# Expert-weight conversions moved from the V stage to the attention stage, and the V and Q weights loaded in pieces

## The chip, the cores and the metric

The kernel runs on one Trainium2 chip, on all 8 cores. Each core computes one of the 8 batch entries from the same weights, and no core waits for another. The metric is device time in microseconds (us) of the slowest core; lower is better. "Rows" below are lines of one profiled execution, taken on the slowest core (core 7).

## The reference, cut to what matters

One layer with attention and a mixture-of-experts feed-forward side by side. Here S = 4096, D = 1024, 16 routed experts of width 256 (two are used per token), two shared experts of width 512.

```python
xn = _layernorm(x)
# attention
xq = einsum('bsd,ed->bse', xn, wq); xk = ... wk; xv = ... wv
xq, xk = apply_rotary(xq, cos, sin), apply_rotary(xk, cos, sin)
attn = softmax(einsum('bqd,bkd->bqk', xq, xk) / sqrt(D))
att = einsum('bsd,ed->bse', einsum('bqk,bkd->bqd', attn, xv), wo)
# experts
probs = softmax(xn @ router_w); weights, indices = top_k(probs, 2)   # normalised
ffn = shared(xn, wg_s, wu_s, wd_s) + sum_e comb[:, e] * (silu(xn @ wg_r[e]) * (xn @ wu_r[e])) @ wd_r[e]
return x + att + ffn
```

## The kernel before

The program is written out by hand as a list of operations for each engine (class `Plan`); every engine runs its own list strictly in order, and semaphores join the lists. All weights come as float32 from device memory. A DMA from the queue of GpSimd (POOL) converts to bfloat16 on its way; the queue of SyncE (SP) carries plain copies. `gload` issues a list of copies on the POOL queue under one of four semaphores in turn, and waits, before its first copy, for the load that used the same semaphore four loads earlier: at most four loads are in flight. `yd` does the same on the SP queue with eight semaphores and one copy each.

There are four stages, and between them `new_phase` makes every engine wait for everything issued so far, DMAs of all queues included.

1. `phase_b1`: layer norm, transposition, the K projection and its rotation. The normalised and transposed input goes to device memory as eight tiles `xn_sp`, 1 MB each.
2. `phase_b2`, the V stage: eight tiles of 512 tokens. For each tile the SP queue loads `c_xnt` (two buffers), TensorE computes, for each 128 tokens, the two halves h of V (eight matmuls each, waiting for the whole of `wvT`), and ScalarE copies each result into `Vs`. At its start the stage issues, on the POOL queue, the load of `wvT` and behind it 32 conversions: for each of the 16 experts `wgu_d` to `wgu_bf` (2 MB read, 1 MB written) and `wdr_d` to `wdr_bf` (half of that), from device memory to device memory. Nothing in the stage reads them.
3. `phase_d`, attention, with eight query tiles `qt` of 512 queries. Its POOL loads are `wqT`, the router weights `rws` and the two halves of `woT`. For each `qt`: router matmuls; then eight projections j, each of eight matmuls with 128 columns of `wqT`, and behind each a rotation (`rope_step`) that needs one pair of table pieces `d_ct`, `d_stl` (256 KB each, two buffers, SP queue). TensorE's list has projection j+1 ahead of the swap matmul of rotation j. Then four blocks `s4` of 128 queries: scores, exponentials, transpositions, the product with V, the output projection, two stores of 128 KB each to `attn_sp` (SP queue), and the router's arithmetic on VectorE. The SP list has, after the eight table pairs of a `qt`, the load of the next `d_xnt`, then the eight stores, and then the table pairs of the next `qt`.
4. `phase_f`, the experts, over eight tiles. Here alone `wgu_bf` and `wdr_bf` are read; the loads wait for `tok_conv`, the state of the four POOL semaphores after the last conversion.

Of the kernel before, what the change touches and what calls it, by code (L numbers as in the profile page):

```python
# [17 lines left out]
D = 1024  # L18
NCH = 8
NE = 16  # L20
# [8 lines left out]
NYS, NAS, NGS = 8, 4, 4  # L29
# [101 lines left out]
class Builder:  # L131
# [330 lines left out]
    def phase_b2(self):  # L462
        P, S = self.P, self.S
        self.new_phase()
        wvT = self.sb("c_wvT", [128, NCH * D], BF16)
        xnt_b = [self.sb("c_xnt%d" % i, [128, NCH * 512], BF16)
                 for i in range(2)]

        tok_wv = self.gload([(wvT[:, :], self.wT_d["wvT"])])
        for e in range(NE):  # L470
            self.gload([(self.wgu_bf[e], self.wgu_d[e])])
            self.gload([(self.wdr_bf[e], self.wdr_d[e])])
        self.tok_conv = [self.P.tok("dG%d" % i) for i in range(NGS)]

        for tt in range(self.NTT):
            xnt = xnt_b[tt % 2]
            bxt = self.B("c_xnt%d" % (tt % 2))
            if tt == 0:
                tldx = self.yd(xnt[:, :], self.xnsp_d[tt, :, :],
                               waits=self.tok_xnsp + bxt.begin())  # L480
                bxt.wrote(tldx)
            else:
                tldx = self._cxn_next
            if tt + 1 < self.NTT:
                bxt2 = self.B("c_xnt%d" % ((tt + 1) % 2))
                self._cxn_next = self.yd(xnt_b[(tt + 1) % 2][:, :],
                                         self.xnsp_d[tt + 1, :, :],
                                         waits=self.tok_xnsp + bxt2.begin())
                bxt2.wrote(self._cxn_next)
            for s4 in range(4):  # L490
                kc = tt * 4 + s4
                q0 = s4 * 128
                for h in range(2):
                    bank = h
                    tpv = self.mm_group(
                        bank, self.pb[bank][:, :],
                        [(xnt[:, c * 512 + q0:c * 512 + q0 + 128],
                          wvT[:, c * D + h * 512:c * D + h * 512 + 512])
                         for c in range(NCH)],
                        waits=bxt.rd() + [tok_wv])  # L500
                    bxt.read(self.mark("T", tpv))
                    tev = P.op("S", "copy",
                               self.Vs[:, kc * D + h * 512:kc * D + h * 512 + 512],
                               self.pb[bank][:, :], waits=self.pbf[bank].rd(),
                               inc="S")
                    self.bank_read(bank, self.mark("S", tev))
                    self.B("Vs").wrote(self.mark("S", tev))


    def phase_d(self):  # L510
# [3 lines left out]
        wqT = self.sb("d_wqT", [128, NCH * D], BF16)  # L514
        woTh = [self.sb("d_woTh%d" % h, [128, NCH * 512], BF16)
                for h in range(2)]
# [9 lines left out]
        rws = self.sb("d_rws", [128, NCH * NE], BF16)  # L526
# [15 lines left out]
        self._at_toks = []  # L542
        qraw = sc2[:, 0:512]
        qswp = sc2[:, 512:1024]
        tok_wq = self.gload([(wqT[:, :], self.wT_d["wqT"]),
                             (rws[:, :], self.rw_d)])
        tok_wo = [self.gload([(woTh[h][:, :], self.woT_d[h])])
                  for h in range(2)]
        t0m = P.op("V", "memset", nmp[:, :], 0.0, inc="V")
        self.B("d_nmp").wrote(self.mark("V", t0m))  # L550
        self._rt_v_last = None
# [27 lines left out]
        for qt in range(self.NTT):  # L579
            bxt = self.B("d_xnt")  # L580
            if qt == 0:
                tldx = self.yd(xnt[:, :], self.xnsp_d[qt, :, :],
                               waits=self.tok_xnsp + bxt.begin())
# [3 lines left out]
            for s4 in range(4):  # L587
                q0 = s4 * 128
                trt = self.mm_group(
                    s4, self.pb[s4][:, 0:NE],  # L590
                    [(xnt[:, c * 512 + q0:c * 512 + q0 + 128],
                      rws[:, c * NE:(c + 1) * NE]) for c in range(NCH)],
                    waits=bxt.rd() + [tok_wq])
                bxt.read(self.mark("T", trt))
                tlg = P.op("V", "tensor_copy",
                           lg4[:, s4 * NE:(s4 + 1) * NE],
                           self.pb[s4][:, 0:NE],
                           waits=self.pbf[s4].rd() + [self._rt_s_prev[s4]],
                           inc="V")
                self.bank_read(s4, self.mark("V", tlg))  # L600
# [4 lines left out]
            for j in range(NCH):  # L605
                pcs = j % 2
                bct, bst = self.B("d_ct%d" % pcs), self.B("d_stl%d" % pcs)
                tc1 = self.yd(ct[pcs][:, :],
                              self.ctab_d[qt, :, j * 512:(j + 1) * 512],
                              waits=bct.begin())  # L610
                bct.wrote(tc1)
                tc2 = self.yd(st[pcs][:, :],
                              self.stab_d[qt, :, j * 512:(j + 1) * 512],
                              waits=bst.begin())
                bst.wrote(tc2)
                bank = 6 + (j % 2)
                tproj = self.mm_group(
                    bank, self.pb[bank][:, :],
                    [(wqT[:, c * D + j * 128:c * D + j * 128 + 128],
                      xnt[:, c * 512:(c + 1) * 512]) for c in range(NCH)],  # L620
                    waits=bxt.rd() + [tok_wq])
                bxt.read(self.mark("T", tproj))
                if pend is not None:
                    qfm_w[pend[0]] = self.rope_step(*pend[1:], dst_w=wq0)
                pend = (j, bank, qraw, qswp, ct[pcs], st[pcs],
                        "d_sc2", "d_sc2", "d_ct%d" % pcs,
                        "d_stl%d" % pcs, 4 + (j % 2),
                        qfm, j * 512, "d_qfm")
# [4 lines left out]
            if qt + 1 < self.NTT:  # L633
                self._dxn_next = self.yd(xnt[:, :], self.xnsp_d[qt + 1, :, :],
                                         waits=self.tok_xnsp + bxt.begin())
                bxt.wrote(self._dxn_next)
            for s4 in range(4):
# [6 lines left out]
                for hf in range(2):  # L644
# [3 lines left out]
                    for j in range(NCH):  # L648
                        for kb in range(NKB):
# [6 lines left out]
                            elif kb == 0:  # L656
# [6 lines left out]
                                waits=w,  # L663
# [6 lines left out]
                    for kb in range(NKB):  # L670
# [6 lines left out]
                                   waits=[tks[kb]] + bnp.rd() + wP + wlp +  # L677
# [7 lines left out]
                def vop(meth, *a, waits=(), **kw):  # L685
# [5 lines left out]
                          waits=[exp_tok[0], exp_tok[1]])  # L691
# [9 lines left out]
                          waits=[self.mark("S", tln)] +  # L701
# [9 lines left out]
                for step in range(self.NKC + LAG):  # L711
                    kc = step - LAG
                    if kc >= 0:
                        slot = kc % 4
                        for h in range(2):
# [5 lines left out]
                                waits=([ptv_tok[kc]] + ogrp[h] +  # L721
                                       self.B("Vs").rd()) if kc == 0 else
# [3 lines left out]
                    if kc_t < self.NKC:  # L726
# [3 lines left out]
                            waits=[exp_tok[0] if kc_t < self.NKC // 2  # L730
                                   else exp_tok[1]])
# [5 lines left out]
                                    waits=self.pbf[bk].rd(),  # L737
# [8 lines left out]
                for h in range(2):  # L746
# [3 lines left out]
                               waits=self.pbf[2 + h].rd() + wO +  # L750
# [7 lines left out]
                for c in range(NCH):  # L758
                    bk = c % 2
                    tmm = self.transpose(bk, Ot[:, c * 128:c * 128 + 128],  # L760
                                         waits=bO.rd())
# [4 lines left out]
                              waits=self.pbf[bk].rd() + self._wOT, inc="V")  # L766
                    self.bank_read(bk, self.mark("V", tv))
                    bOT.wrote(self.mark("V", tv))
                for h in range(2):
# [8 lines left out]
                         for c in range(NCH)],  # L778
                        waits=bOT.rd() + [tok_wo[h]])
# [3 lines left out]
                               waits=self.pbf[bank].rd() + wat, inc="V")  # L783
# [10 lines left out]
                if len(self._cb_pend) >= 1:  # L794
# [6 lines left out]
                            waits=[tnm2, self._rt_v_last], inc="S")  # L801
# [466 lines left out]
```

How the kernel before makes its waits and increments, by code:

```python
    def replay(self, eng_name, eng, sems):  # L93
        for meth, args, kw, waits, incs, drain in self.ops[eng_name]:
            if drain:
                eng.drain()
            for s, v in waits:
                eng.wait_ge(sems[s], v)
            if meth == "_wait_only":
                continue
            inst = getattr(eng, meth)(*args, **kw)
            for s, amt in incs:
                inst = inst.then_inc(sems[s], amt)
```

## Time and profile before

| what | us |
|---|---|
| median of 4 runs | 4758.37 |
| lowest and highest of them | 4293.66, 4811.59 |
| the profiled execution, whole | 4298.08 |
| its span on the slowest core | 4296.5 |
| spans of the 8 cores | 4267.0 to 4296.5 |

Busy shares of the span are PE 82%, DVE 34%, ACT 14%, POOL 1%. These are means over four stages with different limits, so they are read by stage: the start and end of a stage from the order of time, what an engine waited for from the table of waits, and the load on the DMA engines from the table of queues in a window. The stage borders on the slowest core are: V stage from 394 us, attention from 665 us, experts from about 2470 us.

### The profile page before, as it was taken

The numbers are of one execution on the slowest core, as the hardware profiler recorded it, in microseconds if no ns is written. First come the engines' busy times: TensorE is split into PE (matmuls) and PEld (weight loads), VectorE is DVE, ScalarE is ACT, GpSimd is POOL, SyncE is SP. The second block draws the span as 40 slices with busy tenths as digits, with TensorE's granted clock in tenths as the row PEclk, the third lists the DMA queues.
The fourth block names the chain that finished last, engine by engine and source line by source line (L and its number), as shares of the span: only waits on it lengthen the run. The fifth ranks groups of instructions, "written<-read, shape, count | busy, mean of one in ns | idle before, by whom it ended". The sixth has DMA issues, their size and how long they took to land.

```text
span 4296.5 us, 49534 instructions; the slowest of 8 cores (4267.0 to 4296.5 us)
## 1 busy us (share of the span) xinstructions
PE 3506.2 (82%) x15904; PEld 1521.5 (35%) x15904; DVE 1472.1 (34%) x3681; ACT 609.3 (14%) x1507; POOL 22.5 (1%) x48
## 2 busy tenths in 40 slices
PE   4665553878787878788787759999999999999999
PEld 1222221333333333333333324444444444444443
DVE  4664002433434343434344323232323232323131
ACT  3332111111111111111111101010101010101010
POOL 0000000000000000000000000000000000000000
PEclk8777777988998999888899879999999999999999
DMA  5556995010101010100000064444444343435242
GB/s 143 155 163 162 128 131 118 6 55 6 55 6 55 6 45 16 40 21 30 28 23 27 8 168 142 142 144 140 147 137 157 129 166 123 171 115 180 94 171 89
DMA packets 110219, 412.59 MB, mean 96 GB/s; under 512 B 13312, under 2 KB 21760, under 8 KB 87312
## 3 DMA queue, kind: packets, MB, share of 16 engines
q1 hardware_dynamic: 105808, 361.15, 25.3%
q0 software_dynamic: 3008, 39.88, 7.2%
q10 hardware_dynamic: 1152, 8.39, 0.5%
q8 instruction: 135, 2.21, 0.2%
q14 instruction: 116, 0.95, 0.1%
HBM read 415.57 MB, written 58.85 MB: 110 GB/s over the span
## 4 chain that ended last, share of the span: by engine, by line
PE 69%; DMA 13%; DVE 8%; issue 6%; ACT 4%; DVEq 0%; SPq 0%; ACTq 0%; POOL 0%; POOLq 0%
PE pb L101 69%; DMA wdr_bf<-wdr 6%; DMA f_wd<-wdr_bf 3%; DVE d_sc L101 3%; DMA b_x<-x 2%; ACT d_P L101 2%; DVE b_st L101 1%; DVE d_OT L101 1%; DMA f_xnt<-xn_sp 1%; ACT d_sc L101 1%; DVE d_qfm L101 1%; DMA f_wgu<-wgu_bf 1%; DMA c_wvT<-wvT 1%; DMA d_rws<-rw 1%; DVEq L98 0%
## 5 line engine op out<-in xcount | busy, mean ns | idle before, releaser
L101 PE MATMUL pb<-f_xnt,f_wgu 128*128 128x512 bf16 x4096 | 908.2, 380 | 43.5 <-DMA f_xnt<-xn_sp 41.0
L101 PE MATMUL pb<-Vs,d_PT 128*128 128x512 bf16 x2048 | 553.4, 408 | 93.8 <-DVE d_PT L101 93.8
L101 PEld LDWEIGHTS pb<-f_xnt,f_wgu 128*128 128x128 bf16 x4096 | 391.7, 98 | 529.8 <-issue 76.2
L101 PE MATMUL pb<-f_wd,f_h 128*128 128x512 bf16 x2048 | 461.3, 383 | 36.6 <-DMA f_wd<-wdr_bf 22.5
L101 PE MATMUL pb<-Kfm,d_qfm 128*128 128x512 bf16 x2048 | 461.3, 387 | 12.0 <-ACT d_cbt L101 12.0
L101 DVE SCALAR_TENSOR_TENSOR f_uu<-pb,f_cb 128x512 bf16<-128x512 f32 x256 | 177.0, 691 | 577.7 <-PE pb L101 577.7
L101 DVE CAST d_PT<-pb 128x128 bf16<-128x128 f32 x1024 | 289.7, 291 | 235.2 <-PE pb L101 235.2
L101 ACT ACTIVATE f_sg<-pb 128x512 bf16<-128x512 f32 x256 | 152.9, 597 | 1317.4 <-PE pb L101 1074.7
L101 PEld LDWEIGHTS pb<-f_wd,f_h 128*128 128x128 bf16 x2048 | 195.0, 98 | 302.9 <-issue 90.1
L101 PEld LDWEIGHTS pb<-Kfm,d_qfm 128*128 128x128 bf16 x2048 | 202.1, 99 | 261.9 <-issue 34.2
L101 PEld LDWEIGHTS pb<-Vs,d_PT 128*128 128x128 bf16 x2048 | 172.6, 104 | 244.6 <-issue 130.0
L101 PE MATMUL pb<-identS,d_P 128*128 128x128 bf16 x1024 | 229.7, 229 | 22.9 <-ACT d_P L101 22.9
L101 DVE TENSOR_TENSOR f_acc<-pb,f_x 128x512 f32<-128x512 f32 x64 | 43.9, 687 | 536.4 <-PE pb L101 509.8
L101 PE MATMUL pb<-c_wvT,c_xnt 128*128 128x512 bf16 x512 | 127.9, 417 | 118.4 <-DMA c_xnt<-xn_sp 90.4
L101 ACT ACTIVATE d_P<-pb,d_nmp 128x512 bf16<-128x512 f32 x256 | 172.5, 686 | 316.4 <-PE pb L101 316.3
L101 PE MATMUL pb<-d_woTh,d_OT 128*128 128x512 bf16 x512 | 177.0, 521 | 17.6 <-DVE d_OT L101 17.6
L101 PE MATMUL pb<-b_xnt,b_wkT 128*128 128x512 bf16 x512 | 166.8, 488 | 4.1 <-ACT b_xnt L101 4.1
L101 PEld LDWEIGHTS pb<-identS,d_P 128*128 128x128 bf16 x1024 | 106.1, 104 | 164.2 <-issue 66.2
L101 DVE TENSOR_REDUCE d_la<-d_lp 128x1 f32<-128x8 f32 x32 | 5.2, 161 | 390.3 <-ACT d_P L101 390.3
L101 PE MATMUL pb<-d_xnt,d_wqT 128*128 128x512 bf16 x512 | 132.7, 409 | 0.0
L101 PE MATMUL pb<-d_sc,pswapS 128*128 128x512 bf16 x64 | 27.3, 426 | 119.1 <-ACT d_sc L101 119.1
L101 PEld LDWEIGHTS pb<-c_wvT,c_xnt 128*128 128x128 bf16 x512 | 53.6, 106 | 192.6 <-issue 143.2
(87 smaller groups left out, 2309.4 us busy)
## 6 DMA issues: line engine op xcount, KB each, us to landing
f_wgu<-wgu_bf SPq DMA_DIRECT2D x128, 1024.0 KB, 5.0
f_wd<-wdr_bf SPq DMA_DIRECT2D x128, 512.0 KB, 3.4
b_x<-x SPq DMA_DIRECT2D x32, 512.0 KB, 5.2
b_ct<-ctab SPq DMA_DIRECT2D x64, 256.0 KB, 2.9
b_stl<-stab SPq DMA_DIRECT2D x64, 256.0 KB, 3.8
wgu_bf<-wgu POOLq DMA_DIRECT2D x16, 1024.0 KB, 31.5
d_ct<-ctab SPq DMA_DIRECT2D x64, 256.0 KB, 2.8
d_stl<-stab SPq DMA_DIRECT2D x64, 256.0 KB, 3.1
```

What stands on the lines that cost most here:

```text
L101: inst = getattr(eng, meth)(*args, **kw)
```

## The change

In the V stage `wvT` is loaded as two halves, each by eight copies of 512 columns, and the first half's matmuls wait for the first half alone. In the attention stage the router weights are loaded first, under a semaphore of their own; `wqT` follows as eight loads j, each by eight copies of 128 columns, and projection j waits for load j alone. The 32 conversions are taken from the V stage and stand on the POOL queue behind the loads of `woT`. No arithmetic is changed.

```diff
@@ phase_b2
-        tok_wv = self.gload([(wvT[:, :], self.wT_d["wvT"])])
-        for e in range(NE):
-            self.gload([(self.wgu_bf[e], self.wgu_d[e])])
-            self.gload([(self.wdr_bf[e], self.wdr_d[e])])
-        self.tok_conv = [self.P.tok("dG%d" % i) for i in range(NGS)]
+        tok_wv = [self.gload([(wvT[:, c * D + h * 512:c * D + h * 512 + 512],
+                               self.wT_d["wvT"][:, c * D + h * 512:
+                                                c * D + h * 512 + 512])
+                              for c in range(NCH)]) for h in range(2)]
...
-                        waits=bxt.rd() + [tok_wv])
+                        waits=bxt.rd() + [tok_wv[h]])
@@ phase_d
-        tok_wq = self.gload([(wqT[:, :], self.wT_d["wqT"]),
-                             (rws[:, :], self.rw_d)])
+        tok_rws = self.gload([(rws[:, :], self.rw_d)])
+        tok_wqj = [self.gload(
+            [(wqT[:, c * D + j * 128:c * D + j * 128 + 128],
+              self.wT_d["wqT"][:, c * D + j * 128:c * D + j * 128 + 128])
+             for c in range(NCH)]) for j in range(NCH)]
         tok_wo = [self.gload([(woTh[h][:, :], self.woT_d[h])])
                   for h in range(2)]
+        for e in range(NE):
+            self.gload([(self.wgu_bf[e], self.wgu_d[e])])
+            self.gload([(self.wdr_bf[e], self.wdr_d[e])])
+        self.tok_conv = [self.P.tok("dG%d" % i) for i in range(NGS)]
...
-                    waits=bxt.rd() + [tok_wq])
+                    waits=bxt.rd() + [tok_rws])
...
-                    waits=bxt.rd() + [tok_wq])
+                    waits=bxt.rd() + [tok_wqj[j]])
```

## Rows read from the trace of the kernel before

**Rows 1.** The page's part 4: the chain that ended last, by line.

```profile
PE pb L101 69%; DMA wdr_bf<-wdr 6%; DMA f_wd<-wdr_bf 3%; DVE d_sc L101 3%; DMA b_x<-x 2%; ACT d_P L101 2%; DVE b_st L101 1%; DVE d_OT L101 1%; DMA f_xnt<-xn_sp 1%; ACT d_sc L101 1%; DVE d_qfm L101 1%; DMA f_wgu<-wgu_bf 1%; DMA c_wvT<-wvT 1%; DMA d_rws<-rw 1%; DVEq L98 0%
```

**Rows 2.** Waits, whole span: who waited for whom, us in total, times, longest.

```profile
DVE d_nmp L101 <- DMA wdr_bf<-wdr: 270.9, 1, 270.9
...
PE pb L101 <- DMA c_xnt<-xn_sp: 90.4, 6, 25.1
...
PE pb L101 <- DMA d_rws<-rw: 52.1, 1, 52.1
...
PE pb L101 <- DMA c_wvT<-wvT: 27.9, 1, 27.9
```

**Rows 3.** Order of time, PE, 385 to 800: start, us, operation, [idle before].

```profile
419.45 30.69 PE L101 MATMUL pb<-c_wvT,c_xnt 128*128 128x512 bf16 x128 [27.92 <-DMA c_wvT<-wvT]
475.25 16.29 PE L101 MATMUL pb<-c_wvT,c_xnt 128*128 128x512 bf16 x64 [25.11 <-DMA c_xnt<-xn_sp]
...
620.96 16.82 PE L101 MATMUL pb<-c_wvT,c_xnt 128*128 128x512 bf16 x64 [16.36 <-DMA c_xnt<-xn_sp]
...
725.07 15.99 PE L101 MATMUL pb<-Kfm,d_qfm 128*128 128x512 bf16 x64
```

**Rows 4.** Order of time, POOL queue, 385 to 800.

```profile
395.53 0.53 POOL L101 DMA_DIRECT2D c_wvT<-wvT  x1 [393.31 <-issue]
...
621.53 0.50 POOL L101 DMA_DIRECT2D wgu_bf<-wgu  x1 [10.32 <-DMA wgu_bf<-wgu]
...
635.52 0.50 POOL L101 DMA_DIRECT2D wgu_bf<-wgu  x1 [9.21 <-DMA wgu_bf<-wgu]
640.15 0.49 POOL L101 DMA_DIRECT2D wdr_bf<-wdr  x1 [4.14 <-DMA wdr_bf<-wdr]
665.46 0.56 POOL L101 DMA_DIRECT2D d_wqT<-wqT  x1 [24.82 <-DMA wdr_bf<-wdr]
666.02 0.54 POOL L101 DMA_DIRECT2D d_rws<-rw  x1
666.54 1.08 POOL L101 DMA_DIRECT2D d_woTh<-woT  x2
```

**Rows 5.** DMA queues, 420 to 663: packets, MB, share of 16 engines' time.

```profile
q0 software_dynamic: 1251, 24.64, 88.3%
q1 hardware_dynamic: 864, 6.29, 10.5%
```

**Rows 6.** Order of time, ACT, V stage, two of 64 copies.

```profile
426.06 0.59 ACT L101 CAST Vs<-pb 128x512 bf16<-128x512 f32 x1 [2.36 <-PE pb L101]
427.79 0.59 ACT L101 CAST Vs<-pb 128x512 bf16<-128x512 f32 x1 [1.14 <-PE pb L101]
```

**Rows 7.** Windows: us; PE, PEld, DVE, ACT, POOL busy; PEclk, DMA share, GB/s.

```profile
419.40:425.40 6.00, 5.95 (x15) 2.14 (x16) 0.00 (x0) 0.59 (x1) 0.49 (x1) 0.50 0.80 87
425.40:450.10 24.70, 24.70 (x115) 11.05 (x113) 0.00 (x0) 8.20 (x14) 1.58 (x4) 1.00 1.01 117
```

**Rows 8.** Order of time, 385 to 700: the last VectorE operation before the V stage.

```profile
393.70 0.43 DVE L101 TENSOR_TENSOR Kfm<-b_kt,b_kswp 128x512 bf16<-128x512 bf16 x1
```

**Rows 9.** DMA queues, 663 to 724: the POOL queue while `wqT`, `rws`, `woT` load.

```profile
q0 software_dynamic: 589, 4.23, 40.8%
```

**Rows 10.** DMA queues: the SP queue, 912 to 948 (tables), then 725 to 912 (stores).

```profile
q1 hardware_dynamic: 2592, 4.46, 40.7%
...
q1 hardware_dynamic: 912, 1.08, 1.6%
```

**Rows 11.** DMA issues, whole span: count, KB each, median us to landing.

```profile
identS<-ident SPq DMA_DIRECT2D x1, 32.0 KB, 3.0
```

**Rows 12.** Order of time, 905 to 950: end of query tile 0, start of tile 1.

```profile
911.58 2.05 SPq L101 DMA_DIRECT2D attn_sp<-d_at  x2
...
919.73 0.69 DVE L101 TENSOR_TENSOR d_qfm<-d_sc,d_ct 128x512 bf16<-128x512 bf16 x1 [0.17 <-DVE d_sc L101]
```

**Rows 13.** Order of time, 770 to 820: VectorE's idle time inside a block `s4`.

```profile
788.65 0.16 DVE L101 TENSOR_REDUCE d_la<-d_lp 128x1 f32<-128x8 f32 x1 [10.50 <-ACT d_P L101]
```

## The prediction

> **What bounds the kernel now.** I read the chain first [rows 1]: TensorE carries 69% of the span, but one DMA line that no arithmetic of its stage needs, the conversions into `wdr_bf`, carries 6%. The waits say where: VectorE waits once, for 270.9 us, for a conversion, and TensorE for the same stretch in pieces, 90.4 for `c_xnt`, 27.9 for `wvT`, 52.1 for `rws` [rows 2]. Order of time then gives the V stage: POOL issues `wvT` at 395.53, TensorE starts at 419.45 and ends at 620.96 + 16.82 = 637.78, the last conversion lands at 665.46, and only then may `wqT` be issued [rows 3, 4]. So the stage is set by the DMA engines, not by TensorE. The queues show it: the POOL queue held the 16 engines for 88.3% of 420 to 663 and the SP queue for 10.5% [rows 5].
>
> The same two rows tell how the queues share. A POOL packet lasts 0.883 x 243 x 16 / 1251 = 2.74 us, an SP packet 0.105 x 243 x 16 / 864 = 0.47. Six tiles took 864 packets, 9 per engine and tile. If they go in turn, one and one, a tile needs 9 x (2.74 + 0.47) = 28.9 us. From 475.25 to 620.96 five tiles took 145.7 us, 29.1 each [rows 3]. So beside conversions an SP load moves at one packet per POOL packet, whatever its size.
>
> **The V stage without conversions.** The load of `wvT` landed at 419.45 with one tile's 9 packets between; its packets get smaller now, so the second tile's 9 x 0.47 = 4.2 us come between too, and I take the second half as landing at 424 (419 if not, 428 if short rows cost as much again). The first half lets TensorE do 8 matmuls earlier, 1.7 us of work, and then it waits again. Then 63 of 64 groups remain, at 1.73 us each, the spacing of ScalarE's copies [rows 6]: 109 us. The first 6.0 us of a start ran at granted clock 0.50, which is 1.2 GHz, with 15 matmuls in 5.95 us, and the 115 behind them at 1.00 in 24.70, 0.215 each [rows 7]: a start costs 5.95 - 15 x 0.215 = 2.7. Tiles no longer wait, since a load alone needs 4.2 us and a tile computes 13.8. End: 424 + 109 + 2.7 = 535.7. Last copy 0.6, then the step to the next stage, which took 395.53 - 394.13 = 1.4 before [rows 4, 8]: `rws` is issued at T0 = 537.7 instead of 665.46, **127.8 us earlier**.
>
> **Q and output weights.** `rws` is itself a copy of 128 x 128 elements, the shape of a `wqT` piece, and its issue took 0.54 us [rows 4]. So 65 such issues take 35.1 us, to 572.8. Their data: the old loads used 0.408 x 61 x 16 / 16 = 24.9 us of engine time for 4.23 MB [rows 9], half of it `wqT`. The pieces are 9 x 64 = 576 packets per engine; the nearest rows are tables, 0.407 x 36 x 16 / 2592 = 0.09 us per packet of 2 KB, and stores, 0.016 x 187 x 16 / 912 = 0.05 [rows 10]. That bounds them between 12.4 (bytes alone) and 52 us; I take 0.06, 35 us, level with the issue; the upper end adds 17. The semaphores bind only four loads back, 32 pieces. The two `woT` issues (1.08) and their 12.4 us of data, with 1.6 for the last table pair (18 packets), end at 587.9. Projection j waits only for its own piece, so scores of tile 0 start near T0 + 50 = 588 (725.07 before [rows 3]); this date will turn out not to matter.
>
> **The conversions, moved.** They queue behind `woT`. Sixteen pairs cost 14.0 us each by the spacing 621.53 to 635.52, 12.7 by (665.46 - 640.15) / 2 [rows 4], and 13.7 by 2.74 x 1251 x (25.17 / 24.64) / 16 / 16; I take 13.5, so 216 us, with 203 and 224 as ends. Between them go the next `d_xnt` (4.2) and the stores (64 packets, 3.4). They end at 587.9 + 216 + 7.6 = 811.5.
>
> Query tile 0 itself needs nothing from these engines: 588 plus the 187 us from 725.07 to 912 gives 775. Its two stores per block are 18 packets, 18 x 2.8 = 50 us beside conversions, against a block of 46.7, so stores run late by a few us per block; VectorE, which waits for them, has 10.5 us free in each block [rows 13], and all of tile 0 may slip 35 us before it counts.
>
> What is late next is query tile 1. Behind the last stores [rows 12] the SP list issues its first table pair near 775, with 18 store packets and 18 table packets in line at 2.8 us each; conversions last until 811.5, so the pair lands only when they have ended, the 36 packets left then taking at most 0.09 each: 811.5 + 3.2 = 814.7. Before, the first product with the table ran at 919.73 [rows 12]. From there on the two programs are the same, rotation by rotation. The gain is 919.73 - 814.7 = **105.0 us**: 127.8 from the V stage, about 9 from earlier scores, less about 32 in which tile 1 waits for tables. Moving the conversions thus gives back the V stage's idle time and pays a quarter of it again.
>
> Against the profiled execution's own 4298.08 us (span 4296.5) this gives **4193 us**. That execution lies at the low end of the four runs; the median 4758.37 is 10% higher, with three runs from 4724, and the sum is for an execution like the profiled one.
>
> **Rivals.**
>
> A. *Tables are not held up.* If SP packets were served ahead, tile 1 would start at 775 and the whole lead of scores, 725.07 - 588 = 137, would stay: 4161. Against it stands the pace of `c_xnt`, 29.1 us per tile where turns give 28.9. Chance 0.12.
>
> B. *Pieces cost twice their issue*, 1.08 us, on GpSimd or on the DMA engines: 65 x 0.54 = 35 us later conversions, 4228. For it: no row shows many short rows with conversion in a sequence. Against it: `rws` took 0.54 with the next issue right behind. Chance 0.18.
>
> C. *Pieces go one at a time.* This ends on the other side. A 32 KB load with short rows took 3.0 us to land [rows 11]. If each piece waited for the one before, 65 x (3.0 - 0.54) = 160 us for Q, and 16 x 3.0 = 48 instead of 28.5 for V, 19.5: 4193 + 180 = 4373, slower than before. It decides from 2.1 us per piece (65 x 1.56 + 16 x 2.1 - 28.5 = 106), and is over 2% slower from 3.2. Against it: `wqT`, `rws` and `woT` were issued 0.5 us apart without waiting [rows 4]. Chance 0.06. The Trainium skill speaks for it: "DMA: Bandwidth & Descriptors", sections "Anatomy of one DMA" and "Rules for kernel authors", gives a DMA about 2.0 us plus bytes over 436 GB/s, and wants small transfers joined, since under 64 KB they are mostly overhead. By it alone, as an estimate, a piece is 2.15 us and the change comes out even, near 4304; how much of that overlaps in flight no row of before shows.
>
> The change does do what it says, since the barrier waits for the semaphores the conversions used. The remaining 0.04 is for tile 0 slipping by more than 35 us.
>
> **How the numbers follow.** The forecast case has 0.60, with its own range 4176 to 4218 (pairs -13 or +8, pieces +17, landing of `wvT` -5 or +4). Taking in A below and B above gives 4150 to 4250, which leaves out C, the rest, and the far ends. About 2% is what a measurement of this kernel can tell from no change, and 2% below 4298 is 4212. Faster by more: four fifths of the forecast case and A, 0.60. Within 2%: the rest of it, B, most of C: 0.36. Slower by more: 0.04.
>
> **What would show it.** In the profile after: the V stage's matmuls in one run ending near 536, without waits for `c_xnt`; `rws` issued near 538; the last `wqT` piece issued near 573, with 0.54 us between pieces; the last conversion landing near 811; scores of tile 0 from about 588 to 775; VectorE or TensorE waiting some 30 to 45 us for `d_ct` or `d_stl` at the start of query tile 1, and nowhere later; all later tiles as before. It is wrong if the pieces take longer than their issue, if table pairs land within a few us during conversions, or if tile 0's blocks stretch well beyond 47 us.

## The result and the profile after

The changed kernel is faster by a little over one per cent: the ratio of its time to that of the kernel before is 0.9881, with a 95% interval of 0.9856 to 0.9905. The profiled execution took 4240.38 us, with a span of 4238.8 on the slowest core (core 0), against 4298.08 and 4296.5 before. The forecast was 4193, a gain of 105 us; about half of it came. The medians of all executions, 4584.7 after and 4413.14 before, can't be compared, since they mix in executions in which the cores of a die run at a lower clock; the ratio leaves those out.

I read after by the views of before. The chain of work that ended last, by line, has lost the 6% of `wdr_bf` that stood in it [rows 1], but `d_stl`, a table of the rotation, is new in it:

```profile
PE pb L101 70%; DMA f_wd<-wdr_bf 3%; DVE d_sc L101 2%; DMA b_x<-x 2%; ACT d_P L101 2%; DVE b_st L101 1%; DVE d_OT L101 1%; DMA d_stl<-stab 1%; DMA f_xnt<-xn_sp 1%; ACT d_sc L101 1%; DMA f_wgu<-wgu_bf 1%; DVE d_qfm L101 1%; DVEq L98 1%; DVE b_kswp L101 0%
```

In place of the 270.9 us of [rows 2], VectorE now waits 133.7 us for ScalarE's last copy of the V stage. The waits for tables and stores below it are new; before has none of them in this part. The table is for 533 to 900 us, the attention stage up to the first blocks of query tile 1 (who waited for whom, us in total, times, longest):

```profile
DVE d_nmp L101 <- ACT Vs L101: 133.7, 1, 133.7
...
DVE d_sc L101 <- DMA d_stl<-stab: 48.3, 3, 26.0
...
PE pb L101 <- DVE d_qfm L101: 41.2, 1, 41.2
...
DVE d_at L101 <- DMA attn_sp<-d_at: 28.8, 2, 15.1
DVE d_qfm L101 <- DMA d_ct<-ctab: 25.4, 2, 20.0
```

VectorE waits for tables, TensorE waits for VectorE's rotation, and later VectorE waits for stores.

TensorE in order of time shows where (start, us, operation, [idle before]), beside [rows 3]:

```profile
418.07 3.52 PE L101 MATMUL pb<-c_wvT,c_xnt 128*128 128x512 bf16 x8 [20.51 <-DMA c_wvT<-wvT]
423.36 108.94 PE L101 MATMUL pb<-c_wvT,c_xnt 128*128 128x512 bf16 x494 [1.77 <-DMA c_wvT<-wvT]
...
611.88 8.23 PE L101 MATMUL pb<-Kfm,d_qfm 128*128 128x512 bf16 x28
...
661.34 8.91 PE L101 MATMUL pb<-Kfm,d_qfm 128*128 128x512 bf16 x35 [41.23 <-DVE d_qfm L101]
```

The V stage is one run of matmuls without a gap. The first scores of query tile 0, one run of 15.99 us before, are torn in two, and 41.23 us lie between the parts. They end at 670.25, which for a run of 15.99 us would be a start at 654.3; this is the date I use for them below.

POOL's queue for the same time, beside [rows 4]:

```profile
401.56 8.44 POOL L101 DMA_DIRECT2D c_wvT<-wvT  x16 [399.33 <-issue]
534.12 0.53 POOL L101 DMA_DIRECT2D d_rws<-rw  x1 [124.13 <-issue]
534.64 33.76 POOL L101 DMA_DIRECT2D d_wqT<-wqT  x64
567.84 1.62 POOL L101 DMA_DIRECT2D d_woTh<-woT  x2
568.88 1.08 POOL L101 DMA_DIRECT2D wgu_bf<-wgu  x1
...
614.32 0.49 POOL L101 DMA_DIRECT2D wdr_bf<-wdr  x1 [3.78 <-DMA wdr_bf<-wdr]
...
809.95 0.49 POOL L101 DMA_DIRECT2D wdr_bf<-wdr  x1 [5.54 <-DMA wdr_bf<-wdr]
```

And the two engines that meet there: SP's last table loads of query tile 0, then the rotations on VectorE that use them:

```profile
570.58 0.33 SPq L101 DMA_DIRECT2D d_ct<-ctab  x1
571.18 1.56 SPq L101 DMA_DIRECT2D d_stl<-stab  x1
574.63 0.33 SPq L101 DMA_DIRECT2D d_ct<-ctab  x1
576.85 0.33 SPq L101 DMA_DIRECT2D d_stl<-stab  x1
...
858.60 0.38 SPq L101 DMA_DIRECT2D d_ct<-ctab  x1
```

```profile
587.96 0.69 DVE L101 TENSOR_TENSOR d_qfm<-d_sc,d_ct 128x512 bf16<-128x512 bf16 x1 [5.46 <-DMA d_ct<-ctab]
609.46 0.69 DVE L101 TENSOR_TENSOR d_sc<-d_sc,d_stl 128x512 bf16<-128x512 bf16 x1 [20.81 <-DMA d_stl<-stab]
632.92 0.69 DVE L101 TENSOR_TENSOR d_qfm<-d_sc,d_ct 128x512 bf16<-128x512 bf16 x1 [19.96 <-DMA d_ct<-ctab]
659.60 0.69 DVE L101 TENSOR_TENSOR d_sc<-d_sc,d_stl 128x512 bf16<-128x512 bf16 x1 [25.99 <-DMA d_stl<-stab]
...
864.61 0.69 DVE L101 TENSOR_TENSOR d_qfm<-d_sc,d_ct 128x512 bf16<-128x512 bf16 x1 [0.17 <-DVE d_sc L101]
```

These four loads, 256 KB each, were issued within 6.3 us, just behind `woT` (567.84) and the first conversion (568.88). They landed one after the other, 21.5, 23.5 and 26.7 us apart. A load is 9 packets on each engine; 9 turns at 2.8 us (2.74 for a POOL packet by [rows 5], 0.09 for a table's by [rows 10]) are 25 us. So the last two of the eight table pairs of tile 0 needed 89 us, from 570.6 to 659.6, and the scores of tile 0 waited for all eight. The first product of tile 1 (864.61) waited for no table.

The account from 395.53 (start of the V stage before) to the first table product of tile 1, which was at 919.73 [rows 12]. For before, "`rws` issue" is the stage's first POOL issue, 665.46, which there is that of `wqT`:

| stretch | before | after | difference | forecast |
|---|---|---|---|---|
| `wvT` issued (stage 1, unchanged) | 395.53 | 401.56 | +6.0 | 0 |
| V stage, `wvT` issue to `rws` issue | 269.9 | 132.6 | -137.4 | -127.8 |
| `rws` issue to scores of tile 0 | 59.6 | 120.1 | +60.5 | -9.3 |
| scores to first table product of tile 1 | 194.7 | 210.4 | +15.7 | +32 |
| sum | | | -55.1 | -105 |

The span is 57.7 us shorter, so this is nearly all of it. The 6.0 us in the untouched stage 1 is a difference between cores and executions: `wvT` was issued between 390.9 and 398.6 us in the kernels below.

### The profile page after: what moved, and what is told of

Read it like the earlier page. It is cut to its first block, busy times and chain, and to the rows that moved or that the text cites. A ratio compares the mean times of both kernels' runs of the same rounds, so it can differ in the third digit from the quotient of the medians.

```text
span 4238.8 us, 49316 instructions; the slowest of 8 cores (4192.3 to 4238.8 us)
## 1 busy us (share of the span) xinstructions
PE 3477.0 (82%) x15593; PEld 1520.7 (36%) x15904; DVE 1470.8 (35%) x3681; ACT 608.5 (14%) x1507; POOL 63.6 (2%) x126
## 4 chain that ended last, share of the span: by engine, by line
PE 70%; DMA 9%; DVE 8%; issue 6%; ACT 4%; another core or an unknown queue 2%; DVEq 1%; POOL 0%; SPq 0%; ACTq 0%; POOLq 0%
PE pb L101 70%; DMA f_wd<-wdr_bf 3%; DVE d_sc L101 2%; DMA b_x<-x 2%; ACT d_P L101 2%; DVE b_st L101 1%; DVE d_OT L101 1%; DMA d_stl<-stab 1%; DMA f_xnt<-xn_sp 1%; ACT d_sc L101 1%; DMA f_wgu<-wgu_bf 1%; DVE d_qfm L101 1%; DVEq L98 1%; DVE b_kswp L101 0%
## 5 line engine op out<-in xcount | busy, mean ns | idle before, releaser
L101 PE MATMUL pb<-Vs,d_PT 128*128 128x512 bf16 x1992 | 544.1, 407 | 97.2 <-DVE d_PT L101 93.5
L101 PE MATMUL pb<-c_wvT,c_xnt 128*128 128x512 bf16 x502 | 111.9, 383 | 22.8 <-DMA c_wvT<-wvT 22.3
L101 PE MATMUL pb<-f_xnt,f_wgs 128*128 128x512 bf16 x504 | 119.9, 379 | 0.4
```

The source lines that it names most:

```text
L101: inst = getattr(eng, meth)(*args, **kw)
```

## The experiments

Three theories stood at first. **T** (turns): table pairs 6 and 7 of tile 0 were issued while `woT` and conversions stood in the POOL queue, and each of their packets waited out a packet of those. **P** (pieces): the 80 small copies cost time on the DMA engines or on GpSimd. **L** (load): the conversions slow everything beside them by the bytes they move, however these are cut. The forecast's own case, scores of tile 0 on time and only tile 1 waiting, needs the change without T's event.

### Conversions released by tile 0's last rotation

The conversions are taken from behind `woT` and stand, in the list, behind the last `rope_step` of tile 0, whose result the first of them waits for.

```diff
-        for e in range(NE):
-            self.gload([(self.wgu_bf[e], self.wgu_d[e])])
-            self.gload([(self.wdr_bf[e], self.wdr_d[e])])
...
+            if qt == 0:
+                for e in range(NE):
+                    self.gload([(self.wgu_bf[e], self.wgu_d[e])],
+                               waits=[qfm_w[NCH - 1]] if e == 0 else ())
+                    self.gload([(self.wdr_bf[e], self.wdr_d[e])])
...
```

> The changed kernel, but the first conversion waits until the last rotation of query tile 0 is done. Theory T (turns): in the changed kernel the table pairs 6 and 7 of tile 0 stood in turns with woT and conversion packets, tile 0 began 70 us late and ended after the conversions. Here no table load of tile 0 meets a conversion: scores of tile 0 run through from about 590, conversions from about 590 to 825, tile 1 waits for its first tables until about 828 (919.7 before): about 90 us less than before, some 4205 us. Theory P (pieces): the missing gain went into the 80 small copies; they are all still there, so the time stays near the changed kernel's 4246. Theory L (load): whatever runs beside conversions is slow by the bytes moved; same time as T here.

Measured: 4194.43 us in the profiled execution, 0.976 of the 4298.08 before; no interval can be given for it. From POOL, TensorE and VectorE, in order of time:

```profile
524.42 0.53 POOL L101 DMA_DIRECT2D d_rws<-rw  x1 [122.59 <-issue]
```
```profile
581.52 16.49 PE L101 MATMUL pb<-Kfm,d_qfm 128*128 128x512 bf16 x64
```
```profile
820.68 0.69 DVE L101 TENSOR_TENSOR d_qfm<-d_sc,d_ct 128x512 bf16<-128x512 bf16 x1 [17.52 <-DMA d_ct<-ctab]
```

The scores come 57.1 us behind `rws` again, in one piece, though all pieces of `wvT` and `wqT` are still there: P as the cause is refuted. Now tile 1 does wait for its table, 17.52 us, as the forecast's case had it (its date for this product was 814.7, its time 4193). So the forecast's mechanism is that of a kernel which holds the conversions back until tile 0 has its tables, and the lost 46 us are the price of not doing so. That the time comes out at 4194 as well is partly luck: `rws` is 13.3 us ahead of the forecast's date, the scores need 6.8 us more behind it, and from there to the first table product it takes 12.5 us more, with three waits of 13.5 to 13.9 us for stores on VectorE.

### Conversions handed out two pairs per block

```diff
+                for e in range((qt * 4 + s4) * 2,
+                               min(NE, (qt * 4 + s4 + 1) * 2)):
+                    self.gload([(self.wgu_bf[e], self.wgu_d[e])],
+                               waits=[exp_tok[1]])
+                    self.gload([(self.wdr_bf[e], self.wdr_d[e])])
...
```

This stands in place of the block behind `woT`: in each of the first eight blocks `s4` two pairs, released by the exponentials of that block.

> The changed kernel, but two conversion pairs are released in each of the eight blocks of query tiles 0 and 1, after the block's second half of scores and exponentials. T: 2 x 14.5 = 29 us of conversions lie in the 32 us of a block that hold no SP traffic; no table load and hardly a store meets one; tile 0 starts near 590, tile 1's tables come on time near 780: about 135 us less than before, some 4160 us. P: near 4246, since the pieces are still there. L: as T.

Measured: ratio 0.9677 (0.9648 to 0.9706), 4151.67 us in the profiled execution.

```profile
584.50 15.88 PE L101 MATMUL pb<-Kfm,d_qfm 128*128 128x512 bf16 x64
```
```profile
778.62 0.69 DVE L101 TENSOR_TENSOR d_qfm<-d_sc,d_ct 128x512 bf16<-128x512 bf16 x1 [0.17 <-DVE d_sc L101]
```

From its table of queues, 690 to 800 us (issues, KB each, median us to landing):

```profile
d_ct<-ctab SPq DMA_DIRECT2D x8, 256.0 KB, 3.0
d_stl<-stab SPq DMA_DIRECT2D x7, 256.0 KB, 3.1
attn_sp<-d_at SPq DMA_DIRECT2D x4, 128.0 KB, 1.7
```

The same conversions, 48 MB read, no longer delay tile 1's tables (they landed after 3 us) nor the stores (1.7 us): in the gaps between two hand-outs the SP queue has the engines to itself. Rival A's time, 4161, was the price of tables that are not held up; this kernel gets there, not by priority, but because nothing stands beside them.

### One part alone: conversions moved, weights in one piece; and the pieces without the move

The router weights stay ahead of `wqT` here, as in the change.

```diff
...
+        tok_wv = [self.gload([(wvT[:, :], self.wT_d["wvT"])])] * 2
...
+        tok_wqj = [self.gload([(wqT[:, :], self.wT_d["wqT"])])] * NCH
```

> The move alone: conversions behind woT as in the changed kernel, but wvT and wqT each loaded by one copy as before. T: projections start only 24 us into the attention stage, so table pairs 2 to 7 are all issued when conversions run, 50 us a pair in turns: tile 0 can start only when the conversions are nearly over, about 270 us into the stage instead of 60; with the stage 129 us earlier that is some 80 us more than before, about 4375. P: without pieces it is faster than the changed kernel, about 4200. L: like T, slower than the changed kernel.

Measured: 4381.48 us in the profiled execution, 83 us more than the 4298.08 before, again without an interval. The waits of 520 to 900 us, and the scores of tile 0:

```profile
DVE d_sc L101 <- DMA d_stl<-stab: 115.2, 4, 31.0
DVE d_qfm L101 <- DMA d_ct<-ctab: 107.7, 5, 28.7
```
```profile
812.62 15.18 PE L101 MATMUL pb<-Kfm,d_qfm 128*128 128x512 bf16 x64
```

Nine waits, eight of them of 22 to 31 us (222.9 in all), where after has five, three of them of 20 to 26 us (73.7 in all). `wqT` and `woT` are now issued within 2.2 us of `rws` (530.15), so the first conversion leaves 11 us behind `rws` and not 35 (541.16 here, 568.88 in after), and the first rotation comes 32 us behind it and not 19 (561.96 here, 553.59 in after). So more table pairs of tile 0 meet conversions. The scores come 282 us behind `rws`. This is T's event at full size: the move alone, made where the change makes it, loses more than the V stage gains.

The other half keeps the pieces and puts the conversions back behind `wvT`:

```diff
+        for e in range(NE):
+            self.gload([(self.wgu_bf[e], self.wgu_d[e])])
+            self.gload([(self.wdr_bf[e], self.wdr_d[e])])
...
```

> The pieces alone: wvT by halves and wqT by eight pieces as in the changed kernel, conversions in the V stage as before. T: the attention stage starts at 665 as before, scores of tile 0 some 10 us sooner after it than before: about 4287 us, no measurable change. P: slower than before, by up to the 50 us that are missing from the forecast. L: as T.

Measured: ratio 0.9995 (0.997 to 1.0019). The scores came at 729.81, 61 us behind `rws` (668.68), as before (59.6). So in the old place of the conversions the pieces neither cost nor bring anything. In the changed kernel they are worth 4381 - 4240 = 141 us: POOL's queue is busy for 33.76 us with them, which delays the conversions by some 24 us, and the rotations begin some 12 us sooner, so that most table pairs slip through. How much each of the two does was not tried apart.

### The same bytes in shorter rows

```diff
-            self.gload([(self.wgu_bf[e], self.wgu_d[e])])
-            self.gload([(self.wdr_bf[e], self.wdr_d[e])])
+            self.gload([(self.wgu_bf[e][:, a:a + 1024],
+                         self.wgu_d[e][:, a:a + 1024])
+                        for a in range(0, 4096, 1024)])
+            self.gload([(self.wdr_bf[e][:, a:a + 1024],
+                         self.wdr_d[e][:, a:a + 1024])
+                        for a in range(0, 2048, 1024)])
```

This is the changed kernel with each conversion cut into copies of 1024 columns, in the same place and order. T says that a turn beside a small packet is short; L says that nothing changes.

> The changed kernel, but each conversion is cut into copies of 1024 columns (rows of 4 KB read and 2 KB written, where the trace shows packets of some 32 KB written that last 4.6 us); the same bytes, queue and place. T (turns, one packet of each queue): a POOL packet now lasts about 4.6 x 2 / 32 = 0.3 us, so a table load beside conversions takes 9 x (0.3 + 0.1) = 4 us instead of 26; tile 0 starts near 590, tile 1 on time: about 135 us less than before, some 4160. L (bytes moved decide): the conversions still fill the DMA engines, table pairs 6 and 7 land as late as in the changed kernel: about 4246.

Measured: ratio 0.973 (0.9707 to 0.9754), 4177.46 us. The two tables of queues stand side by side, of after for 690 to 800 us and of this kernel for 600 to 660 (packets, MB, share of the 16 engines' time; then issues, KB each, median us to landing):

```profile
q0 software_dynamic: 598, 11.76, 98.7%
q1 hardware_dynamic: 524, 0.48, 1.5%
...
attn_sp<-d_at SPq DMA_DIRECT2D x4, 128.0 KB, 46.3
```
```profile
q0 software_dynamic: 3432, 6.24, 92.5%
q1 hardware_dynamic: 299, 0.33, 2.5%
...
attn_sp<-d_at SPq DMA_DIRECT2D x2, 128.0 KB, 10.2
```

The POOL queue moves the same bytes per us (0.107 and 0.104 MB), and fills the engines in both. But its packet lasts 0.987 x 110 x 16 / 598 = 2.9 us in the one and 0.925 x 60 x 16 / 3432 = 0.26 in the other, and a store lands in 10.2 us in place of 46.3. The scores of tile 0 stood almost in one piece (2.46 us of wait in them):

```profile
589.48 7.47 PE L101 MATMUL pb<-Kfm,d_qfm 128*128 128x512 bf16 x28
599.41 7.71 PE L101 MATMUL pb<-Kfm,d_qfm 128*128 128x512 bf16 x35 [2.46 <-DVE d_qfm L101]
```

L is refuted: at the same bytes per us the stores land four to five times sooner. What counts is how the bytes are cut. T's number was too good, however: the two stores of a block, 18 packets in turn with as many of POOL's of 0.26 us, would need 4.7 us, and they take more than twice that. What a turn is was then asked of rows of 512 columns:

```diff
...
+                        for a in range(0, 4096, 512)])
...
```

> The changed kernel with conversions cut into copies of 512 columns (1 KB rows written, half those of the 1024-column kernel). There the 9 packets of a store took 10.2 us beside conversions, 1.13 us per packet, while a POOL packet lasted 0.26 us: about four POOL packets for one SP packet instead of one. If a turn is a fixed number of rows, the store lands in about 5 to 6 us here and the time falls by some 10 us, to about 4165; if a turn is a fixed amount of bytes, or if the conversions fill the engines whatever the rows (theory L), it lands in about 10 us as before and the time stays near 4176.

Measured: ratio 0.978 (0.971 to 0.9851), which can't be told from 1024 columns. From its table of queues, 600 to 660 us:

```profile
q0 software_dynamic: 6740, 6.14, 101.1%
...
attn_sp<-d_at SPq DMA_DIRECT2D x2, 128.0 KB, 11.1
```

A POOL packet lasts 0.14 us here, half as long as with 1024 columns, and the store lands no sooner. So a turn is not one packet of POOL once packets are short; these two shapes fit a turn of about the same number of bytes, which is an estimate and was not tested by itself. The two stores of a block, 18 packets per engine, landed within some 12 us of the first issue in both kernels, 0.7 us per packet: in that time the POOL queue moves two to three packets of 1024 columns or five of 512, some 5 KB written on an engine.

The last experiment on the pieces is the move alone with the short rows, `wvT` and `wqT` each in one copy:

> The move alone with small rows: wvT and wqT by one copy each, conversions behind woT in copies of 1024 columns. T: the six table pairs issued beside conversions take about 5 us each instead of 50, tile 0 starts some 65 us into the attention stage: about 4175, some 200 us faster than the move alone with large rows (4381). L: as slow as that, about 4380.

Measured: ratio 0.9734 (0.9692 to 0.9776), 4180.64 us. Scores of tile 0 come in one piece:

```profile
614.62 16.00 PE L101 MATMUL pb<-Kfm,d_qfm 128*128 128x512 bf16 x63
```

The same move that lost 83 us with whole conversions gains about 115 with short rows: 4381.48 - 4180.64 = 201 us come from nothing but the shape of the copy. And with short rows the delay by the pieces is no longer needed (4177.46 with them).

### Whether anything is left in the pieces, and in `woT`

Paced conversions, with `wqT` in one copy:

> The paced kernel (two pairs per block, 0.968 of before) with wqT loaded by one copy again. T: in the kernel before, scores of tile 0 began 59.6 us after the stage's first POOL issue with one copy, in the paced kernel 57.4 us after it with pieces, since woT holds up the last table pairs there: the same time within 5 us, ratio 0.967 to 0.969. P: if pieces cost, faster than the paced kernel by 10 us or more, under 0.966.

Measured: 4147.59 us in the profiled execution and 4155.45 in another, against 4151.67 with the pieces; a difference of that size was not resolved. The scores stand 57.2 us behind `rws` in it, and 57.4 with pieces. That is not because the pieces bring nothing. With them the first rotation comes 16.9 us behind `rws` (544.05 - 527.12), with `wqT` whole 29.8 (559.58 - 529.79). With `wqT` whole the rotations then follow each other every 4.06 us and none waits for a table; with pieces this lead is lost again, as the last projections wait for their pieces and the last rotation but one for its tables (2.33 and 4.37 us). The next kernel shows what those loads stand beside.

Paced conversions, and `woT` too held back until the last rotation of tile 0:

```diff
+            if qt == 0:
+                tok_wo = [self.gload([(woTh[h][:, :], self.woT_d[h])],
+                                     waits=[qfm_w[NCH - 1]])
+                          for h in range(2)]
...
```

> The paced kernel with the two woT loads waiting, too, until the last rotation of tile 0 is done; they are needed some 40 us later. T: table pair 7 no longer stands in turns with woT, so the 10 us wait ahead of the scores of tile 0 goes: 8 to 10 us faster than the paced kernel, ratio about 0.9655. L: the same gain. P: no gain.

Measured: no ratio could be had from these executions. In the profiled one the scores stand 45.6 us behind `rws` (572.25 - 526.70). The same kernel was run once more:

> The kernel that paces the conversions and starts woT after tile 0's rotations, once more, for its time against the kernel before. T: tile 0 begins 8 us sooner than in the paced kernel (575.9 - 526.7 = 49.2 us after the stage's first POOL issue against 57.4), so about 4140 us, ratio 0.963 to 0.966.

Measured: ratio 0.9653 (0.9616 to 0.969), 4132.39 us in the profiled execution. Scores in one piece, 47.3 us behind `rws` (523.26) and not 57.4:

```profile
574.25 1.06 POOL L101 DMA_DIRECT2D d_woTh<-woT  x2 [16.72 <-DVE d_qfm L101]
```
```profile
570.59 16.35 PE L101 MATMUL pb<-Kfm,d_qfm 128*128 128x512 bf16 x64
```

So `woT` alone, 2 MB, held the last pieces of `wqT` and the last tables by 10 us. Without it no rotation waits for a table, they follow each other every 4.06 us, and the lead of the pieces stays (47.3 us, where `wqT` whole has 57.2). A kernel with `wqT` whole and `woT` late was not run. This is the best kernel of the study, 3.5% below before; its interval and that of the paced kernel overlap.

The dates side by side (us; scores of after are the 654.3 worked out above; for before, `rws` is the first POOL issue):

| kernel | `rws` issued | scores of tile 0 | first table product of tile 1 | span |
|---|---|---|---|---|
| before | 665.46 | 725.07 | 919.73 | 4296.5 |
| after | 534.12 | 654.3 | 864.61 | 4238.8 |
| held until the last rotation | 524.42 | 581.52 | 820.68 | 4192.9 |
| paced | 527.12 | 584.50 | 778.62 | 4150.1 |
| paced, `woT` late | 523.26 | 570.59 | 765.65 | 4130.8 |
| move alone | 530.15 | 812.62 | 1007.73 | 4379.9 |
| move alone, 1024 columns | 528.35 | 614.62 | 811.25 | 4179.1 |

In every row 3365 to 3377 us of the span lie behind the first table product of tile 1: all but some 12 us of the effect lies ahead of that date.

## Why the prediction was wrong

**What bounds the kernel: right.** The V stage was held by the DMA engines, and without conversions it is one run of matmuls at full clock, without waits for `c_xnt`. A window over it (us; PE, PEld, DVE, ACT, POOL busy; PEclk, DMA share, GB/s) shows the second start without the slow clock of [rows 7]:

```profile
423.30:533.00 109.70, 108.41 (x494) 49.24 (x504) 0.00 (x0) 36.85 (x63) 0.00 (x0) 1.00 0.17 58
```

**The V stage: right, small by 10 us.** Forecast 127.8, measured 137.4. The second half of `wvT` landed 21.8 us after the first issue (423.36 - 401.56) where 28.5 was taken, and the restart cost of 2.7 us fell away: the first 8 matmuls, 3.52 us long, had just run, and the granted clock behind them was 1.00, the higher of the two levels. The 1.7 us that the first half was to bring has its size: with whole `wvT` the stage took 134.2 and 133.8 us in the two kernels that move alone, with halves 130.4 to 133.1.

**The pieces: right.** 64 issues took 33.76 us, 0.53 each, and the last projection waited 4.81 us for its own; rivals B (pieces at twice their issue) and C (pieces one at a time) did not occur. Their data took 0.04 us per packet (0.665 x 34 x 16 / 8584, from the queue's row for 534 to 568 us), not the 0.06 that was taken, and so less than the issue:

```profile
q0 software_dynamic: 8584, 1.96, 66.5%
...
d_wqT<-wqT POOLq DMA_DIRECT2D x64, 32.0 KB, 4.2
```

The runs of the pieces alone (0.9995) and of `wqT` whole beside paced conversions show no cost of theirs in the time. The Trainium skill's rule, "DMA: Bandwidth & Descriptors", section "Rules for kernel authors", that transfers under 64 KB are mostly overhead and should be joined, would have made them cost; the traces don't bear it out for copies in flight together: they landed 4.2 us after issue in the median and were issued every 0.53 us.

**The step that failed: "scores of tile 0 start near T0 + 50 = 588 ...; this date will turn out not to matter".** It was sized in one clause: `woT` costs 12.4 us "with 1.6 for the last table pair (18 packets)", which is 18 x 0.09, the price of tables alone on the engines. The same text had, two paragraphs earlier, the rule that an SP packet beside POOL packets takes 2.8 us, and used it for tile 1's tables and for the stores. By that rule the four loads that were issued between 570.6 and 576.9 are 36 packets x 2.8 = 101 us, and the last of them lands near 672; measured, 89 us and 659.6. The scores, which need all eight pairs, so stand 120 us behind `rws` and not 50. So it wasn't the rule that was missing, but the question which SP loads are still due when the first POOL packet of the new neighbour arrives. The forecast's own dates held the answer: it let the issues of `wqT` end at 572.8 and the scores begin at 588, so the last table pairs had to be issued close to 572.8, with `woT` and the first conversions right behind the pieces. "Query tile 0 itself needs nothing from these engines", the text went on, though each link of the chain of rotations has a load in it.

**From there the mechanism that was forecast did not come to bear.** The forecast had tile 1 waiting 32 us for tables behind conversions. After, tile 0 was 70 us later than forecast (654.3 against 534.1 + 50), and VectorE waited 28.8 us more for stores, of which 15.7 show in the account; together this is beyond the 35 us by which, as the text said, tile 0 may slip before it counts. That case was among the rest, with a chance of 0.04. It is the one that happened. The conversions themselves were sized a little short: thirteen pairs from 614.32 to 809.95 took 15.05 us each, not 13.5. The last landed 19.4 us behind its issue, at 829 and not 811.5, and it didn't matter, since tile 0 ended later still. The forecast's range was added up a little wrong: its terms give 4175 to 4222, not 4176 to 4218, and nothing hangs on it.

**The rivals.** A's time was nearly that of the paced kernel, but its mechanism (tables served ahead) is refuted by the 21 to 27 us between two landings. The turns, on which the forecast argued against A, are confirmed: 9 packets, 25 us. The Trainium skill has the same rule, in "DMA: Bandwidth & Descriptors", section "Queues, rings and completion order": an engine goes round its queues and takes a whole packet from each; the rows agree with it as long as the packets are long, and with rows of 1024 and 512 columns a turn took more than one of the packets that the profile counts on POOL's queue. Whether these are the page's packets, no run shows.

**Not tried.** The conversions left out altogether, and wider tables in fewer packets, were not run. Of the 47.3 us between `rws` and scores in the last kernel, 7.1 pass until `rws` has landed (530.36 - 523.26) and TensorE waits 4.2 more for `wqT`; no rotation in it waits for a table.

## What to carry to other kernels

Before a large background transfer is moved, list every small load on the other queues that is due while it runs, in the old place and in the new one, and price each at its packets times the background's packet length, above all the links of a chain in which each step waits for a load of its own. If the background can't be placed where nothing is due, hand it out in portions behind the work (4240 to 4152 us here) or cut its rows shorter (4240 to 4177); both leave the bytes as they are. An edit that looks like part of the gain, as the pieces of `wqT` do, may at the same time hide a loss, and only running each part alone tells.

## What the runs showed of the hardware

- Loads of 256 KB on the SP queue landed 21 to 27 us apart beside whole conversions (25 to 32 in the kernel that moves alone), and 3 us after their issue beside nothing, whereas before, a load of 1 MB took 29.1 us beside them: the time goes by packets per engine (9 in both), not by bytes.
- Whole conversions were packets of 2.9 us on average. Cut to rows of 1024 columns they were packets of 0.26 us at the same rate (0.104 MB per us against 0.107), so the short rows cost the conversions nothing that shows.
- With short rows a turn did not shrink with the packet: some 0.7 us per SP packet at both 0.26 and 0.14 us per POOL packet. Why, no run here shows.
